# Other orders around the boundaries of looped sequences in a layer of expert networks and matrix memory

## What was changed

In sequences of the loop: (1) TensorE makes the state decays of chunk 3 ahead of the gate products of the next sequence, not behind them; (2) the carry product comes ahead of the fourth product of Q, not of the second (also before the loop); (3) the last transposes of the output stand behind the columns of the next sequence and ahead of its first decays and scores, and ScalarE copies them out before its first decays; (4) VectorE scales the next norm in chunk 1 before it updates the state and gates; (5) the copies of gates into bf16 parts become a function of their own, which VectorE runs after the last variance; (6) of the last head norm of each sequence GpSimd does the root alone, and VectorE the three elementwise steps, as both did already for the last two chunks of the last sequence. The first hunk (a renamed semaphore) is left out.

```diff
@@ -532,11 +532,11 @@
                                 row("bdown", D).unsqueeze(1).to_broadcast([P, 4, D]), ALU.add).then_inc(ubd_ready, 1)
-            def last_roots(c):
-                pool.wait_ge(hvar_ready, (NB - 1) * NC + c + 1)
-                g.tensor_tensor(HS[:, 3, :], HS[:, 2, :], MHALF[:, 0:H], ALU.pow).then_inc(last_rstd, 1)
+            def roots(b, c):
+                pool.wait_ge(hvar_ready, b * NC + c + 1)
+                g.tensor_tensor(HS[:, 3, :], HS[:, 2, :], MHALF[:, 0:H], ALU.pow).then_inc(roots_ready, 1)
             def head_norm(b, c):
@@ -561,13 +561,13 @@
                     add_bdown(b + 1)
                     head_norm(b, 2)
-                    head_norm(b, 3)
+                    roots(b, 3)
                     return
                 pool.wait_ge(*pj_full_at(b, "s3"))
                 token_numbers(1)
-                last_roots(2)
-                last_roots(3)
+                roots(b, 2)
+                roots(b, 3)
                 pool.wait_ge(slots_filled[1], 16 * NFILL)
                 pool.wait_ge(pos_ready[1], 1)
@@ -580,7 +580,7 @@
             add_bdown(0)
             with pool.Fori(0, NB - 1) as b:
-                step.loop(b, 3 * NC)
+                step.loop(b, 3 * (NC - 1))
                 sequence(b, False)
             step.looped(NB - 1)
@@ -816,8 +816,9 @@
                     take(b + 1, 0, "s")
                     head_columns(b + 1)
+                out_t(b, 3)
+                if not last:
                     decays(b + 1, 0, 0)
-                out_t(b, 3)
             def split_weights():
@@ -1053,12 +1054,12 @@
                     .then_inc(dm_full, 1)
-            def head_qk(b, high, low, name, between=None):
+            def head_qk(b, high, low, name, between=None, at_=1):
                 if name == "q":
                     pe.wait_ge(xc_low, b + 1)
                 for m in range(4):
-                    if m == 1 and between:
+                    if m == at_ and between:
                         between()
                     dst = pj_wait(b, f"{name}{m}")
@@ -1205,11 +1206,12 @@
                     k_tokens(b, c + 1)
                 elif not last:
+                    state_decays(b, c)
                     head_gates(b + 1)
                 if last and c == 3:
                     early_logits(1)
                     early_logits(2)
-                else:
+                elif more:
                     state_decays(b, c)
                 if nxt:
@@ -1229,9 +1231,11 @@
                     head_x(b + 1)
-            def open_sequence(b):
+            def open_sequence(b, between=None):
                 head_columns(b)
+                if between:
+                    between()
                 pe.wait_ge(m3_ready, b + 1)
                 decays(b, 0, 0)
@@ -1244,12 +1248,11 @@
                         down_out(b, c)
                     return
-                head_qk(b + 1, WQH, WQL, "q", lambda: head_carry(b + 1))
+                head_qk(b + 1, WQH, WQL, "q", lambda: head_carry(b + 1), 3)
                 transpose_out(b, 2)
                 head_qk(b + 1, WKH, WKL, "k", lambda: down_out(b, 2))
                 project(b + 1, 0, "s")
-                open_sequence(b + 1)
-                transpose_out(b, 3)
+                open_sequence(b + 1, lambda: transpose_out(b, 3))
                 down_out(b, 3)
@@ -1260,7 +1263,7 @@
             project(0, 0, "r")
             pe.wait_ge(w_low, 1)
-            head_qk(0, WQH, WQL, "q", lambda: head_carry(0))
+            head_qk(0, WQH, WQL, "q", lambda: head_carry(0), 3)
             head_qk(0, WKH, WKL, "k")
             project(0, 0, "s")
@@ -1759,6 +1762,8 @@
                                 ROWM[:, :].unsqueeze(1).to_broadcast([P, 2, NC * NP_]), ALU.mult).then_inc(rows_ready, 1)
+            def gate_copies(b):
                 do(v.scalar_tensor_tensor(out=REST[:, :], in0=MHI[:, :], scalar=NMU[:, 0:1], in1=MM[:, :],
@@ -1836,13 +1841,14 @@
                 v.tensor_scalar(HS[:, 2, :], HS[:, 1, :], 1.0 / HD, 1e-6, ALU.mult, ALU.add).then_inc(hvar_ready, 1)
-            def last_norm(c):
-                dve.wait_ge(last_rstd, c - 1)
+            def norm_products(b, c):
+                dve.wait_ge(roots_ready, b + c - 2 if c == 3 and not (isinstance(b, int) and b == NB - 1) else b + c - 1)
                 flat = H2[:, :, :].rearrange("p h d -> p (h d)")
                 do(v.tensor_tensor(H2[:, :, :], H2[:, :, :], bc(HS[:, 3, :], [P, H, HD]), ALU.mult))
                 do(v.tensor_tensor(flat, flat, row("mhg", HID), ALU.mult))
-                dve.wait_ge(*pj_read_at(NB - 1, f"s{c}"))
+                dve.wait_ge(*pj_read_at(b, f"s{c}"))
                 v.tensor_tensor(flat, flat, SK[c], ALU.add).then_inc(hn_ready, 1)
@@ -1877,7 +1883,7 @@
                 if last and c == 3:
                     early_choice()
-                    last_norm(2)
+                    norm_products(b, 2)
                 if c == 3 and not last:
                     low_xc(b + 1)
@@ -1890,14 +1896,14 @@
                 if c == 0 and not last:
                     norm_moments(b + 1)
+                if c == 1 and not last:
+                    scale_norm(b + 1)
                 if more:
                     new_state(b, c)
...
                 if c:
                     gate(b, c - 1)
-                if c == 1 and not last:
-                    scale_norm(b + 1)
                 centre(b, c)
                 if c == 2 and not last:
@@ -1911,11 +1917,12 @@
                     early_firsts()
                 variance(b, 3)
+                if not last:
+                    gate_copies(b + 1)
                 if last:
                     early_route()
                 update_x(b, 2)
-                if last:
-                    last_norm(3)
+                norm_products(b, 3)
                 gate(b, 3)
                 if not last:
@@ -1932,8 +1939,9 @@
             take_r(0, 0)
             gate_rows(0)
+            gate_copies(0)
             weigh(0, 0, 0)
-            PER = 62
+            PER = 64
             with dve.Fori(0, NB - 1) as b:
                 step.loop(b, PER)
                 sequence(b, False)
```

More of the change, by code:

```diff
@@ L295, in macaron @@
         ranks_full, pos_ready, scattered = per_ffn("ranks_full"), per_ffn("pos_ready"), per_ffn("scattered")
-        scattered_early, last_rstd = sem("scattered_early"), sem("last_rstd")
+        scattered_early, roots_ready = sem("scattered_early"), sem("roots_ready")
         eid_ready, xb_loaded = per_ffn("eid_ready"), per_ffn_ring("xb_loaded")
```

## What the kernel has to compute

```python
x = x + 0.5 * moe(layernorm(x))            # route to one expert of 8, relu network of width 512
x = x + block(layernorm(x))
x = x + 0.5 * moe(layernorm(x))

# block:
xn  = layernorm(x) * ln_g + ln_b
x_t = xn @ W_up_l.T + b_up_l
r_t = xn @ W_up_r.T + b_up_r
x_c = silu(causal_conv_over_features(x_t))
x_skip = x_c @ W_skip.T + b_skip
q, k, v = x_c @ W_q.T + b_q, (x_c @ W_k.T + b_k) / 8, x_t @ W_v.T + b_v
i_pre, f_pre = soft_cap(x_c @ W_i.T + b_i), soft_cap(x_c @ W_f.T + b_f)
o = sigmoid(x_t @ W_o.T + b_o)
def step(carry, inp):                      # over the tokens of a sequence
    c, n, m = carry
    m_t = maximum(ft + m, it)
    ie, fe = exp(it - m_t), exp(ft - m_t + m)
    c = fe * c + ie * outer(vt, kt)
    n = fe * n + ie * kt
    return (c, n, m_t), (c @ qt) / maximum(sum(n * qt), 1)
h = o * scan(step)
hn = layernorm_per_head(h) * mh_g + mh_b   # the head norm
out = ((hn + x_skip) * silu(r_t)) @ W_down.T + b_down + x
```

## Baseline

| | before |
|---|---|
| time, median of 3 runs | 492.26 us (491.55 to 493.35) |
| profiled execution, its own time | 491.25 us |
| its span | 489.4 us |
| TensorE matmul busy | 394.3 us, 81% |
| TensorE weight load busy | 331.5 us, 68% |
| VectorE busy | 329.3 us, 67% |
| ScalarE busy | 216.5 us, 44% |
| GpSimd busy | 182.9 us, 37% |
| mean granted TensorE clock | 0.905 |

### One profiled run, no edit

One profiled execution on the slowest core, in us unless ns is written; L12 is line 12 of the kernel. 1 busy time (PEld: TensorE's weight loads), 2 busy tenths in 40 slices (PEclk: granted clock), 3 DMA queues, 4 the chain that ended last, 5 costly groups with the idle time before them and its releaser, 6 DMA issues.

```text
span 489.4 us, 10045 instructions
## 1 busy us (share of the span) xinstructions
PE 394.3 (81%) x2986; PEld 331.5 (68%) x3003; DVE 329.3 (67%) x1006; ACT 216.5 (44%) x557; POOL 182.9 (37%) x167
## 2 busy tenths in 40 slices
PE   5447999806999889899889899789898983199980
PEld 5322999804877668777668677678677882199980
DVE  3692677677257789268789277788287788557763
ACT  2531344414455573445473355463455550144430
POOL 4374245520014432414531414541214416724550
PEclk9999799957999997999997999998999965579995
DMA  9982122179700000000000000000000400222216
GB/s 295 377 342 59 35 68 74 48 256 365 272 1 1 3 1 0 2 0 0 0 0 0 0 0 0 0 0 0 0 1 2 171 2 32 60 50 66 70 53 177
DMA packets 25659, 35.31 MB, mean 72 GB/s; under 512 B 3521, under 2 KB 17729, under 8 KB 25121
## 3 DMA queue, kind: packets, MB, share of 16 engines
q1 hardware_dynamic: 21554, 26.24, 16.5%
q0 software_dynamic: 2496, 5.13, 3.1%
q10 hardware_dynamic: 1584, 3.63, 2.1%
HBM read 17.52 MB, written 17.47 MB: 71 GB/s over the span
## 4 chain that ended last, share of the span: by engine, by line
PE 33%; issue 31%; POOL 15%; DVE 11%; DMA 5%; ACT 3%; POOLq 0%; DVEq 0%; SPq 0%; ACTq 0%
PE bank L855 30%; POOL HS L545 3%; POOL W1R L548 3%; POOL W1R L546 2%; POOL slots L495 2%; POOL W1R L551 2%; POOL LA L526 2%; DMA QKT<-by_token 2%; PE bank L972 1%; DMA XB<-slots 1%; PE bank L876 1%; DMA by_token<-YB,IDX 1%; DMA WR<-w_router 1%; ACT SELQ L640 1%; ACT WVT L749 1%
## 5 line engine op out<-in xcount | busy, mean ns | idle before, releaser
L519 POOL DMA_INDIRECT by_token<-YB,IDX x46 | 43.9, 955 | 58.9 <-DVE YB L1539 58.3
L545 POOL TENSOR_TENSOR HS<-HS,MHALF 128x8 f32<-128x8 f32 x14 | 23.0, 1644 | 102.0 <-DVE HS L1837 102.0
L855 PE MATMUL bank<-XBT,W1R 128*128 128x128 f32 x368 | 52.8, 290 | 1.0 <-DVE W1R L1527 1.0
L749 ACT ACTIVATE WVT<-bank,AC 128x128 f32<-128x128 f32 x128 | 36.5, 375 | 32.7 <-PE bank L855 32.7
L855 PE MATMUL bank<-W,HT 128*128 x368 | 50.0, 280 | 0.0
L855 PEld LDWEIGHTS bank<-XBT,W1R 128*128 128x128 f32 x368 | 48.0, 204 | 1.9 <-ACT XBT L655 1.6
L855 PEld LDWEIGHTS bank<-W,HT 128*128 128x128 f32 x368 | 46.2, 197 | 0.3
L713 ACT ACTIVATE QKT<-bank,COLS 128x512 f32<-128x512 f32 x32 | 22.0, 688 | 42.8 <-PE bank L855 42.8
L495 POOL DMA_INDIRECT slots<-XN,POS x32 | 31.6, 988 | 16.6 <-issue 16.6
L855 PE MATMUL bank<-VX,WOT 128*128 128x65 f32 x256 | 36.5, 303 | 0.0
L1533 DVE TENSOR_SCALAR HT<-bank,W1R 128x128 f32<-128x128 f32 x92 | 28.0, 346 | 10.5 <-PE bank L855 8.8
(11 more groups left out here) (342 smaller groups left out, 1018.1 us busy)
## 6 DMA issues: line engine op xcount, KB each, us to landing
slots<-FILL SPq DMA_DIRECT2D x37, 258.0 KB, 5.4
W<-w SPq DMA_DIRECT2D x2, 2048.0 KB, 14.7
XB<-slots SPq DMA_DIRECT2D x46, 64.5 KB, 1.8
W<-w SPq DMA_DIRECT2D x1, 2064.0 KB, 15.9
QKT<-by_token SPq DMA_DIRECT2D x8, 256.0 KB, 4.0
slots<-QKT SPq DMA_DIRECT2D x1, 1483.5 KB, 11.4
X<-x SPq DMA_DIRECT2D x4, 256.0 KB, 5.5
out<-X SPq DMA_DIRECT2D x4, 256.0 KB, 2.3
```

The source lines that it names most:

```text
L519: g.indirect_dma_start(out=by_token[f], out_offset=bass.IndirectOffsetOnAxis(ap=IDX[:, j:j + 1], axis=0), in_=YB[:, j, :], in_offset=None) ...
L545: step.do(g.tensor_tensor(HS[:, 3, :], HS[:, 2, :], MHALF[:, 0:H], ALU.pow))
L749: ins = a.activation(DT[:, hf, m, :], DM[:, m * P:(m + 1) * P], ACT.Exp, bias=AC[:, c, h:h + 1])
L855: return t_.matmul(o, l, r, start=start, stop=stop, skip_group_check=True)
```

## Forecast, written ahead of the run

TensorE was taken to bound the looped sequences, so its waits could be won: 3 x (1.25 + 0.75 + 1.35) = 10 us, plus 0.5 before the loop, off 492.26 gives 481.8; predicted 481.5 us, between 473 and 487.

## Timing with the edit

Change in run time: -1.6%.

| | before | after |
|---|---|---|
| time, median of 4 runs | 491.90 us (489.72 to 493.35) | 483.94 us (483.43 to 484.73) |
| ratio, 95% interval | | 0.9843 [0.9809, 0.9876] |
| profiled execution, its own time | 491.25 us | 484.73 us |
| its span | 489.4 us | 482.9 us |
| mean granted TensorE clock | 0.905 | 0.92 |

The account below looks back on a forecast made before the run.

Parts of the forecast that it names:

- the branch that had one chance in four: Chunk 3: the shorter wait for scaled Q averts the clock's fall, up to 10 us more, near 472; one in four.
- The term of 1.35 us: Sequence boundary: last transposes fill 0.66 us of the wait for ScalarE's columns, and the down products' 0.7 us wait goes.
- the way to no gain: Clock's fall stays and a second, costing 3.4 us, comes each period where TensorE's work shifts, eating the 10 us: 492 us.
- The first term: Chunk 1: scaling fills VectorE's idle 1.23 us; centring ends 1.25 us earlier, and TensorE's 1.9 us wait for X shrinks by that.
- The second term: Chunk 3: state decays ahead of the gate products shrink TensorE's 1.2 us wait for scaled Q by about 0.75 us.
- the window of 8 us at 0.58: Right after the 1.2 us wait the granted clock falls, 0.58 over 8 us, losing 3.4 us each period.
- The products of the last head norm on VectorE: Boundary: the head norm must end sooner; its three products on VectorE are no later than on GpSimd.
- The later carry product: Before the loop: saves perhaps 0.5 us.

## Review

### Why the prediction was right in its range and wrong in several of its steps

The forecast was 481.5 us; 483.9 was measured. The sum had three terms for each of the three looped sequences, 1.25, 0.75 and 1.35 us, together 10 us, and 0.5 us ahead of the loop. The loop became 7.3 us shorter. The terms of the sum brought 5.1 us of their 10.5, and 2.2 us came from the clock, which the sum left out. That the time lies only 2.4 us from the forecast is therefore in part luck. The range, 473 to 487, also left out the 472 us of the branch that had one chance in four.

**The main cause** is the boundary between two sequences. The last transposes of the output now fill TensorE's wait for ScalarE's columns, and their copy is ready before the down products. From the columns to the next transposes of K the stretch fell from 5.9 to 4.55 us in every period, 1.34 us each, 4.0 of the 7.3 us. With this order alone undone in the new kernel a period without a fall of the clock was 1.32 us longer. The ratio was then 0.9995, but that is not the boundary's alone (all other parts of the change, without this one, gained nothing): in two of the three periods the clock also fell, 1.55 us more each. The term of 1.35 us was right in size and in mechanism.

**It reaches the end only in company.** The order alone, made in the old kernel, gained nothing (ratio 1.0002): in two periods of three TensorE came sooner and waited 1.54 us for the head norm, and in one of them the clock fell in chunk 2. With the bf16 gate copies moved behind the last variance as well that wait was gone, and the ratio was still 0.9989, since the granted clock fell to 1.2 GHz for 3.5 us behind a 1.9 us wait for VectorE's update of X, in two periods of three, which made them 1.3 to 1.4 us longer than the one without. With the scaling of the next norm moved too, which cuts that wait to 1.0 us, that fall came in no period and the ratio was 0.9849, as good as the whole change; the falls in chunk 3 shrank as well, from 7 us in every period to 7, 0 and 3.5 us, and why they did is open. The prediction had named a second fall of the clock as the way to no gain; it came, but in the kernels that had the new boundary and lacked the moved scaling, and it cost 1.3 to 1.4 us and not 3.4.

**The first term failed in its size.** The scaling was to fill VectorE's idle 1.23 us and bring centring forward by 1.25 us. But VectorE was idle while GpSimd multiplied. Begun during its products, the two scaling instructions took 1.08 and 1.64 us (0.68 and 0.69 alone) and the state update behind them 1.49 us (0.86 before), each ending just after a product of GpSimd did. So centring came 0.06 us sooner; TensorE's wait for VectorE's update of X shrank by 0.9 us because 0.8 us of a new one, for the gated output of chunk 0, went ahead of it. With the scaling alone put back in the new kernel, a period without a fall of the clock was 0.09 us longer: that is what the move is worth there. Its larger worth is the clock behind the shorter wait, which the prediction didn't see. The Trainium skill, "GPSIMD Engine Reference", section 1, Specifications, says that GpSimd's SBUF interfaces are shared with VectorE, with contention for VectorE instructions in a two-port mode or with two SBUF inputs. The trace agrees: an instruction with two SBUF inputs went from 0.69 to 1.64 us, while the read of the gate projection, one of whose inputs is in PSUM, took 0.68 us beside a GpSimd product too, when it was put ahead of the gate scans. An instruction with one input of 128x128 in SBUF went from 0.22 to 1.07 us; no run shows in which mode it ran.

**The second term reached its wait and not the time.** With the state decays ahead of the gate products, TensorE's wait for the scaled Q went from 1.2 to 0.3 us. But the next work of TensorE, the second product of Q, needs a bank that VectorE reads only after the gate scans, and there it now waits 2.2 us. With the state decays alone put back in the new kernel, that wait was 1.66 us, the one for the scaled Q 1.2, and a period 0.28 us longer: the term is worth 0.3 us, not 0.75. The prediction took the list of TensorE's waits as all there was to win and did not ask when VectorE would free the bank; at the half clock of the kernel before TensorE came late enough never to show that wait. With the read put ahead of the gate scans, the 2.2 us wait went and 0.75 us of it reached the period; a new wait of 1.5 us came further on.

**The clock was a branch of one chance in four, worth up to 10 us; it came in part and was worth less.** The prediction said that a shorter wait for the scaled Q may avert the fall of the clock behind it. The falls in chunk 3 went from 7 us in each period to 3.5 us in one. In the old kernel with order, copies and scaling changed, a period with a fall of 7 us took 70.4 us and one without took 69.1: 1.3 us, not the 3.4 us that the window of 8 us at 0.58 seemed to offer; the rest turned into waits for VectorE. So, as an estimate from these two kernels, about 3 x 1.26 = 3.8 us of the 7.3 come from there, less 1.6 us for the one fall left, which came behind the 2.2 us wait and hid nothing. As a check, the new kernel without the new boundary has a period without a fall of 70.15 us, 1.6 us under the old 71.8, and 1.26 + 0.28 + 0.09 is 1.63. The Trainium skill, "TensorE: Matmul & The Clock Gate", Part 1, gives the clock two states, 1.2 and 2.4 GHz; the windows inside a fall agree, 0.51 to 0.54, and those without one have 1.00.

**The products of the last head norm on VectorE gave nothing,** where the prediction counted them as needed for the boundary. With them back on GpSimd an undisturbed period took the same 68.8 us. It is the later gate copies that start the root sooner.

**The later carry product** was to save 0.5 us ahead of the loop. The profile of the kernel before shows no wait ahead of that product, and TensorE's wait for VectorE's read of the gate projection grew from 0.21 to 0.51 us, so that the second product of Q began 2.1 us after the first in both kernels. Nothing was saved, and the loop began 0.7 us later, of which 0.4 us were there before the first products of the block.

Summed over the three periods: 4.0 us from the boundary, 3 x (0.28 + 0.09) = 1.1 us from the two shorter waits, and 2.2 us net from the clock make the 7.3 us. The clock's share is worked out across two kernels and is the least sure of the three. What stays open is why the clock falls in one period and not in another with the same instructions. Over all profiles, with the 1.2 us wait for the scaled Q in place it fell in chunk 3 in 14 of 18 periods, 11 times for 7 us and 3 times for 3.5; with the 0.3 us wait in 4 of 15, for 3.5 us each. That is a tendency, not a rule, and with the state decays alone put back it fell in only one period of three.

### What to carry to other kernels

An idle stretch of VectorE is no free slot while GpSimd works on SBUF: look at GpSimd's timeline in the same microseconds before a move is priced, and count a moved instruction as done only after the GpSimd step that it falls into. A wait of the bounding engine is won only up to the next thing that it needs from another engine, so follow the earlier arrival forward to the next bank or buffer and ask who frees it, above all where a low clock has hidden that engine's lateness. A part of a reordering that gives nothing by itself can still be needed for the whole gain, and undoing one in the new kernel and making one in the old are different questions: ask both.

### What the runs showed of the hardware

- The granted clock fell to half at the end of, or up to 2.7 us behind, waits of TensorE of 1.2 to 2.2 us amid steady work. A 1.94 us wait for X was followed by a fall in 4 of the 9 periods whose boundary had the new order of the transposes, and in none of the 6 profiled of the kernel before; a wait of 1.0 us there was followed by none in 18 periods.
- What a fall costs hangs on the wait behind it: one of 3.5 us cost 1.6 us where it came behind the 2.2 us wait for VectorE, 1.2 to 1.4 us behind the wait for X, and 0.03 us where it lay ahead of a 1.66 us wait, which it shortened to 0.19.
- Six VectorE instructions whose inputs all lie in SBUF (the two of the scaling, the first of the state update, three of the gate scans), begun during one of GpSimd's 128x512 steps, ended a fixed time after that step did, whatever was left of it. Over all profiles there are 205 such instances: each ended 0.12 to 0.15 us short of its own time (0.22 to 0.69 us) after the product's end, so that the state update's first took anything from 0.43 to 1.49 us. Begun 0.04 us before a product, the scan took its own 0.42 us, in all 18 instances. With one operand in PSUM, the read of the gate projection took 0.68 us beside a product.
- That holds back the gate scans in chunk 3. Their three instructions ahead of the loop in the kernel before, with GpSimd idle, then in its second period, then in the second period of the kernel after with GpSimd's products there:

```profile
120.57 0.22 DVE L1737 TENSOR_SCALAR F<-TIF 128x128 f32<-128x128 f32 x1
120.82 0.42 DVE L1738 TENSOR_TENSOR_SCAN FL<-K,F 128x128 f32<-128x128 f32 x1
121.28 0.29 DVE L1739 SCALAR_TENSOR_TENSOR AG<-TIF,FL 128x128 f32<-128x128 f32 x1
```

```profile
256.32 1.28 DVE L1737 TENSOR_SCALAR F<-TIF 128x128 f32<-128x128 f32 x1
257.64 0.42 DVE L1738 TENSOR_TENSOR_SCAN FL<-K,F 128x128 f32<-128x128 f32 x1
258.10 1.18 DVE L1739 SCALAR_TENSOR_TENSOR AG<-TIF,FL 128x128 f32<-128x128 f32 x1
```

```profile
254.33 1.07 DVE L1740 TENSOR_SCALAR F<-TIF 128x128 f32<-128x128 f32 x1
255.43 1.52 DVE L1741 TENSOR_TENSOR_SCAN FL<-K,F 128x128 f32<-128x128 f32 x1
256.98 1.26 DVE L1742 SCALAR_TENSOR_TENSOR AG<-TIF,FL 128x128 f32<-128x128 f32 x1
```

```profile
253.30 2.02 POOL L546 TENSOR_TENSOR W1R<-W1R,HS 128x512 f32<-128x512 f32 x1
255.39 1.28 POOL L548 TENSOR_TENSOR W1R<-W1R,ROWS 128x512 f32<-128x512 f32 x1
256.83 1.27 POOL L551 TENSOR_TENSOR W1R<-W1R,SK 128x512 f32<-128x512 f32 x1 [0.16 <-POOL W1R L548]
```

They take 3.85 us in the kernel after, 2.9 in chunk 3 of the kernel before, and 0.93 alone: 2.9 us more than alone on the chain that TensorE waits 2.2 us for. That this delay causes the wait was not tried by moving GpSimd's work away.
